# Strip-wise token transfers and reordered ends of the attention stage in a MetaFormer layer

### Which function is being tuned?

```python
x = x + conv(_ln_c(x))            # x: (8 images, 128 channels, 56, 56), f32
t = to_tokens(x)                  # (8, 3136, 128)
t = t + ffn(_ln_t(t))             # spectral filters: causal FFT convolution over the channel-mixed tokens
# _ln_c, _ln_t: (v - mean) / sqrt(var + eps) over the 128 channels of a pixel
# conv: q, k, v = xw @ W_qkv + b for 7 x 7 windows of 8 x 8 pixels
#       logit = mean(q) . mean(k) between windows, top 4 windows of each
#       attn  = softmax(q k^T) over the 4 x 64 pixels of those windows, 8 heads of 16
#       out   = (attn v + depthwise3x3(v)) @ W_o + b_o
```

### What does the change do?

- Tokens go out and come in by strip: a strip's store waits for its residual, its load for its store and for its centring matmul in the second norm. Image 0 is loaded by seven transfers too, ahead of the constants.
- In the last steps of the second norm, PE, ACT and DVE take up strips 0 and 1 of the next image's first norm. The rest starts behind DFT matmul 3 (`LAG` 4 to 3) and takes 7 steps instead of 9.
- The first output projection and residual stand ahead of the last window's values and sums.
- Key projections run one strip ahead of the queries, on PE and DVE.
- The first window's scores and maxima stand ahead of the wait for, and the copy of, the last strip's value tokens.

The bodies of the norm step's parts are those of before, taken out into functions, with waits counted over the whole run.

```diff
-        NGROUP, LAG = 16, 4
+        NGROUP, LAG = 16, 3
 # SyncE
-                def load_image(b):
-                    sp.wait_ge(normed, 14 * b + FREE)
-                    alone(sp)
-                    sp.wait_ge(x2_stored, 16 * b + 16 * FREE)
-                    sp.dma_start(xs[:], x_d[bass.ds(b, 1)].rearrange("a c t -> (a c) t")).then_inc(x_loaded, 16)
-
-                load_image(0)
+                def load_strip(b, k):
+                    g = 7 * (b - 1) + k
+                    if b:
+                        sp.wait_ge(centre_ready, 14 * b - 7 + k + 1)
+                        sp.wait_ge(x2_stored[g % 2], 16 * (g // 2 + 1) + 16 * FREE)
+                    sp.dma_start(image(xs, k), image(x_d[b], k)).then_inc(x_loaded[k], 16)
+
+                def store_strip(b, k):
+                    g = 7 * b + k
+                    sp.wait_ge(x2_ready, g + 1)
+                    sp.wait_ge(x2_stored[g % 2], 16 * (g // 2) + 16 * FREE)
+                    sp.dma_start(image(x2_d[b], k), image(xs, k)).then_inc(x2_stored[g % 2], 16)
+
+                for k in range(NW):
+                    load_strip(0, k)
...
-                    sp.wait_ge(x2_ready, 7 * b + 7)
-                    sp.dma_start(x2_d[bass.ds(b, 1)].rearrange("a c t -> (a c) t"), xs[:]).then_inc(x2_stored, 16)
-                    if not final:
-                        load_image(b + 1)
+                    for k in range(NW + 1):
+                        if k < NW:
+                            store_strip(b, k)
+                        if k and not final:
+                            load_strip(b + 1, k - 1)
 # TensorE
+                    def keys(k):
+                        if k >= 2:
+                            pe.wait_ge(k_done, 7 * b + k - 1)
+                        nc.tensor.matmul(ps[:, 2 * (k % 2) + 1, 0:ROW], wqkv[:, C:2 * C], image(xn, k), start=True, stop=True).then_inc(k_ready, 1)
+
+                    keys(0)
                     for k in range(NW):
...
-                        nc.tensor.matmul(ps[:, p, 0:ROW], wqkv[:, 0:C], xk, start=True, stop=True).then_inc(qk_ready, 1)
-                        nc.tensor.matmul(ps[:, p + 1, 0:ROW], wqkv[:, C:2 * C], xk, start=True, stop=True).then_inc(qk_ready, 1)
+                        nc.tensor.matmul(ps[:, p, 0:ROW], wqkv[:, 0:C], xk, start=True, stop=True).then_inc(q_ready, 1)
+                        if k + 1 < NW:
+                            keys(k + 1)
...
-                    pe.wait_ge(vt_done, 28 * b + 28)
-                    pe.wait_ge(v_done, 7 * b + 7)
                     for k in range(NWIN + 2):
                         if k < NWIN:
                             scores(b, k)
+                        if k == 0:
+                            pe.wait_ge(vt_done, 28 * b + 28)
+                            pe.wait_ge(v_done, 7 * b + 7)
+                        if k == NWIN + 1:
+                            project(b, 0)
...
-                    pe.wait_ge(o_evac, NWIN * b + NWIN + 2)
-                    project(b, 0)
-                    for k in range(NW + 2):
+                    for k in range(NW):
                         if k + 1 < NW:
                             project(b, k + 1)
                         norm_step(b, 1, k)
+                    if not final:
+                        centre_strip(b + 1, 0, 0)
+                    variance(b, 1, NW - 1)
+                    spread(b, 1, NW - 2)
+                    if not final:
+                        centre_strip(b + 1, 0, 1)
+                        variance(b + 1, 0, 0)
+                    spread(b, 1, NW - 1)
...
-                        if not final and LAG <= q < LAG + NW + 2:
+                        if not final and LAG <= q < LAG + NW:
                             if q == LAG:
-                                pe.wait_ge(x_loaded, 16 * b + 32)
-                            norm_step(b + 1, 0, q - LAG)
+                                centre_strip(b + 1, 0, 2)
+                                variance(b + 1, 0, 1)
+                                spread(b + 1, 0, 0)
+                            else:
+                                norm_step(b + 1, 0, q - LAG + 2)
 # ScalarE
-                    for k in range(NW + 1):
+                    for k in range(NW):
                         norm_step(b, 1, k)
+                    if not final:
+                        square(b + 1, 0, 0)
+                    deviation(b, 1, NW - 1)
+                    if not final:
+                        centre_out(b + 1, 0, 0)
+                        square(b + 1, 0, 1)
+                        deviation(b + 1, 0, 0)
+                        centre_out(b + 1, 0, 1)
 # VectorE
+                    maxima(b, 0)
                     spread_tokens(b, NW - 1)
...
                     for k in range(NWIN + 3):
-                        if k < NWIN:
+                        if 0 < k < NWIN:
                             maxima(b, k)
+                        if k == NWIN + 2:
+                            residual(b, 0)
                         if k >= 3:
                             inverse_sum(b, k - 3)
...
-                    residual(b, 0)
                     for k in range(NW + 2):
                         if k + 1 < NW:
                             residual(b, k + 1)
                         norm_step(b, 1, k)
+                    if not final:
+                        invert(b + 1, 0, 0)
```

More of the change, by code:

```diff
@@ L207, in attention_and_dft @@
         ps = ctx.enter_context(nc.psum_tensor("ps", [C, 8, 512], F32))
-        consts_loaded, x_loaded, ready0, x2_stored = map(sem, ("consts_loaded", "x_loaded", "ready0", "x2_stored"))
+        consts_loaded, ready0 = map(sem, ("consts_loaded", "ready0"))
+        x_loaded = [sem(f"x_loaded{k}") for k in range(NW)]
+        x2_stored = [sem("x2_stored0"), sem("x2_stored1")]
         centre_ready, centered, squared, var_ready, std_ready, inverted, spread_ready, normed = map(
             sem, ("centre_ready", "centered", "squared", "var_ready", "std_ready", "inverted", "spread_ready", "normed"))
-        qk_ready, vv_ready, q_done, k_done, v_done, vt_done, sums_done, xsum_done, sums_ready = map(
-            sem, ("qk_ready", "vv_ready", "q_done", "k_done", "v_done", "vt_done", "sums_done", "xsum_done", "sums_ready"))
+        q_ready, k_ready, vv_ready, q_done, k_done, v_done, vt_done, sums_done, xsum_done, sums_ready = map(
+            sem, ("q_ready", "k_ready", "vv_ready", "q_done", "k_done", "v_done", "vt_done", "sums_done", "xsum_done", "sums_ready"))
         logit_ready, topk_step, route_stored, route_loaded = map(
@@ L260, in _ @@
             def _(sp):
-                for s in (x2_stored, route_stored, *u_stored):
+                for s in (*x2_stored, route_stored, *u_stored):
                     sp.sem_inc(s, 16 * FREE)
-                def load_image(b):
-                    sp.wait_ge(normed, 14 * b + FREE)
-                    alone(sp)
-                    sp.wait_ge(x2_stored, 16 * b + 16 * FREE)
-                    sp.dma_start(xs[:], x_d[bass.ds(b, 1)].rearrange("a c t -> (a c) t")).then_inc(x_loaded, 16)
-                load_image(0)
+                def load_strip(b, k):
[11 more added lines that the diff above has]
+                    load_strip(0, k)
                 loads = [
@@ L325, in _ @@
                 whole_image(NIMG - 1, True)
-                sp.wait_ge(x2_stored, 16 * NIMG + 16 * FREE)
+                for s in range(2):
+                    sp.wait_ge(x2_stored[s], 16 * len(range(s, 7 * NIMG, 2)) + 16 * FREE)
                 for s in range(2):
@@ L390, in _, with centre_strip @@
                 pe.wait_ge(ready0, 10)
+                def centre_strip(b, which, k):
+                    n = 14 * b + 7 * which + k
+                    if which:
+                        pe.wait_ge(x2_ready, 7 * b + k + 1)
+                    else:
+                        pe.wait_ge(x_loaded[k], 16 * b + 16)
+                    if n >= 1:
+                        pe.wait_ge(centered, n)
+                    nc.tensor.matmul(ps[:, 2, 0:ROW], centre_mat[:], image(xs, k), start=True, stop=True).then_inc(centre_ready, 1)
@@ new lines, in variance @@
+                def variance(b, which, k):
+                    n = 14 * b + 7 * which + k
+                    pe.wait_ge(squared, n + 1)
+                    if n >= 1:
+                        pe.wait_ge(std_ready, n)
+                    for j in range(4):
+                        last = nc.tensor.matmul(ps[32 * j:32 * j + 32, 3, 0:QT], qmean[:], sq[:, n % 2, j * QT:(j + 1) * QT],
+                                                start=True, stop=True)
+                    last.then_inc(var_ready, 1)
@@ new lines, in spread @@
+                def spread(b, which, k):
+                    n = 14 * b + 7 * which + k
+                    if which and k == 0:
+                        pe.wait_ge(o_evac, NWIN * b + NWIN + 2)
+                    pe.wait_ge(inverted, n + 1)
+                    pe.wait_ge(normed, n + FREE)
```

(96 more changed lines are left out.)

### Where does the old version spend its time?

The page is one execution under the profiler, slowest core; times in us unless marked ns, Lnnn a source line. Parts: engine busy times, 40 slices in busy tenths (PEclk is TensorE's granted clock), DMA queues, the critical chain, the costliest instruction groups (busy, mean ns, idle before and its releaser), DMA issues. The chain is left out here.

```text
span 3278.4 us, 149972 instructions
## 1 busy us (share of the span) xinstructions
PE 3038.6 (93%) x63612; PEld 2326.7 (71%) x63612; DVE 2250.3 (69%) x4158; ACT 2018.6 (62%) x4288; POOL 853.7 (26%) x2721
## 2 busy tenths in 40 slices
PE   6999999989989989989899857999999999999898
PEld 3765756746747747657657514888888888888798
DVE  4877867867868868768778648666666666666344
ACT  5866867858858758768668547555555555555210
POOL 3632623604505405315225200111111111111000
PEclk9999999999999999999999977999999999999899
DMA  1221221221222122122212272232323323232698
GB/s 39 49 67 59 49 76 50 49 80 46 48 81 45 41 84 48 38 87 49 65 59 49 65 122 62 71 87 86 87 83 88 88 84 90 85 87 82 153 253 256
DMA packets 210051, 261.44 MB, mean 80 GB/s; under 512 B 28617, under 2 KB 187797, under 8 KB 201051
## 3 DMA queue, kind: packets, MB, share of 16 engines
q1 hardware_dynamic: 209371, 251.71, 28.6%
HBM read 122.17 MB, written 78.08 MB: 61 GB/s over the span
## 5 line engine op out<-in xcount | busy, mean ns | idle before, releaser
L1351 DVE COPY gf<-psb 128x512 f32<-128x512 f32 x800 | 515.6, 686 | 321.9 <-PE psb L1183 313.2
L595 ACT ACTIVATE shared<-ps,nmax 128x256 f32<-128x256 f32 x1568 | 616.0, 476 | 191.8 <-DVE nmax L688 190.4
L1290 ACT ACTIVATE gf<-psb 128x512 f32<-128x512 f32 x800 | 435.6, 595 | 441.1 <-PE psb L1183 440.9
L688 DVE TENSOR_REDUCE nmax<-ps 128x2 f32<-128x512 f32 x784 | 505.4, 686 | 174.7 <-PE ps L432 173.6
L346 POOL COPY ksel<-kT 128x64 f32 x1568 | 321.9, 247 | 621.3 <-DVE kT L769 585.2
L1183 PEld LDWEIGHTS psb<-vcur,ms 114*128 114x128 bf16 x12800 | 400.6, 98 | 80.7 <-issue 77.9
L1183 PE MATMUL psb<-vcur,ms 114*128 114x64 bf16 x12800 | 444.9, 193 | 9.4 <-issue 8.3
L444 PE MATMUL ps<-ident,shared 128*128 128x128 f32 x3136 | 440.2, 284 | 8.8 <-ACT probT L604 5.7
L444 PEld LDWEIGHTS ps<-ident,shared 128*128 128x128 f32 x3136 | 344.7, 143 | 145.6 <-issue 136.5
L604 ACT ACTIVATE probT<-ps 128x512 f32<-128x512 f32 x784 | 431.8, 619 | 3.0 <-PE ps L444 3.0
L358 POOL COPY vsel<-vtok 64x256 f32 x784 | 320.3, 434 | 434.9 <-PE ps L460 429.7
(11 more groups left out here) (132 smaller groups left out, 3633.8 us busy)
## 6 DMA issues: line engine op xcount, KB each, us to landing
vsel<-vtok SPq DMA_DIRECT2D x784, 64.0 KB, 2.0
spectrum_scratch<-shared SPq DMA_DIRECT2D x32, 792.0 KB
product_scratch<-zst SPq DMA_DIRECT2D x99, 256.0 KB, 3.3
xin<-spectrum_scratch SPq DMA_DIRECT2D x49, 512.0 KB, 5.4
mix<-const_part_join_dram SPq DMA_DIRECT2D x49, 512.0 KB, 4.8
yin<-product_scratch SPq DMA_DIRECT2D x48, 384.0 KB
xs<-in_x_dram SPq DMA_DIRECT2D x8, 1568.0 KB, 6.7
x_scratch<-xs SPq DMA_DIRECT2D x8, 1568.0 KB, 5.2
```

What stands on the lines that cost most here:

```text
L595: nc.scalar.activation(prob[:, w % 2, hp, :], ps[:, hp, 0:TOPK * WT], ACT.Exp, bias=nmax[:, w % 2, hp:hp + 1]).then_inc(exp_done, 1)
L688: nc.vector.tensor_reduce(nmax[:, w % 2, 2 * a:2 * a + 2], ps[:, 2 * a:2 * a + 2, 0:TOPK * WT], AX.X, ALU.max, negate=True).then_inc(max_d ...
L1290: nc.scalar.activation(dst, src, ACT.Copy).then_inc(g_evac1, 1)
L1351: nc.vector.tensor_copy(dst, src).then_inc(g_evac0, 1)
```

### What were the times without the change?

| | before |
|---|---|
| median of 3 executions | 3281.91 us (3273.21 to 3283.76) |
| the profiled execution's own time | 3280.25 us |
| its span in the profile | 3278.4 us |
| PE busy | 3038.6 us, 93% |
| DVE busy | 2250.3 us, 69% |
| ACT busy | 2018.6 us, 62% |
| mean granted clock of TensorE | 0.967 |
| image 1, second norm's stretch 444 to 463 us | PE busy 16.58 of 19.00 us |
| image 1, stretch 463 to 479 us (end of the norm, transposes, first DFT) | PE busy 11.45 of 16.00 us |
| image 1, stretch 479 to 505 us (DFT with the next norm) | PE busy 24.28 of 26.00 us |
| image 2, stretch 505 to 528 us (projection) | PE busy 20.52 of 23.00 us |
| image loads issued at | 1.05, 239.67, 470.14, 702.78, 933.82, 1166.04, 1399.02, 1631.74 us |

### Faster or slower?

Run time went down by 1.1%.

| | before | after |
|---|---|---|
| median | 3282.29 us | 3245.79 us (3242.21 to 3253.47, 4 runs) |
| ratio to before | | 0.9893 (95% interval 0.9873 to 0.9912) |
| the profiled execution's own time / span | 3280.25 / 3278.4 us | 3246.25 / 3244.5 us |
| mean granted clock | 0.967 | 0.970 |

What follows compares the result with a forecast made beforehand. TensorE was taken as close to full where the change acts, so only its idle gaps could be won. 15 + 14 + 6 - 2.5 = 32 us gave about 3250 us, with some returning as waits 3253 us, between 3237 and 3272.

Steps and rivals of the forecast that it cites:

- two norm steps fewer beside the DFT: Next image's first norm beside the DFT: two steps fewer save 2.5 us, net 2.1 us, seven times: 15 us.
- a longer drain: End of the second norm: the matmuls moved into TensorE's idle gaps there lengthen that chain, charged 0.4 us.
- an earlier second norm: Start of the second norm: centring directly follows the last values, about 1.8 us saved, eight times: 14 us.
- earlier scores: First scores no longer wait 1.99 us for the last value tokens; 0.8 us counted, eight times: 6 us saved.
- a later start: Kernel start: six more load issues of about 0.42 us ahead of the constants cost 2.5 us.
- the strips: Token transfers by strip: they bring nothing themselves, being early enough that nothing waits.
- The feared way to a slower kernel: Second norm's end: next image's work holds it up two rounds of 2.2 us; 16 us added, 3298 us; slower 0.05.

### Why the time came out near the prediction, and which steps of it failed

The prediction was 3253 us, by four terms: two norm steps fewer beside the DFT less a longer drain (15 us), an earlier second norm (14 us), earlier scores (6 us), a later start (2.5 us lost). The measured time is 3245.79 us. Direction and range hold, but that the sum came so near is in part luck. The two largest gains were put too high, by 7.3 and by some 3 to 6 us, the start was charged 2.5 us that it did not cost, and the largest single effect, 12.9 us, was left out.

**The main cause** is that three pieces of the next image's first norm, two centrings and one variance, fill TensorE's gaps in the drain of the second norm, its last steps, in which little else is left for TensorE. With that filling alone undone the changed kernel took 3272.38 us beside 3285.18 for the kernel before, a ratio of 0.9954 where the whole change has 0.9893: 20 us, over half of the 35 saved. It acts in two ways. The transposes behind the drain are shorter, because TensorE's clock no longer falls, and the DFT has less norm work beside it. In one trace of each kernel these give 13.9 and 11.0 us, and the longer drain takes 2.4 us back.

**Left out: TensorE's clock.** The prediction costed the drain's gaps as idle time to be used and took the transposes behind them as they were. But the thin drain also lowers the granted clock. In the kernel before, it is 0.57 to 0.72 in three stretches that hold the transposes of an image. From the first transpose to the first DFT matmul the 8 images together take 51.2 us, and 38.3 after the change. The 12.9 us were shown to be the clock, not the moved work and not the DMA: spare matmuls in the same gaps of the kernel before, whose result nobody reads, bring the clock to 1.00, the 51.2 us to 36.1 (in the last image too, whose drain the change leaves empty), and the kernel about 19 us down (ratio 0.9941, interval 0.9917 to 0.9965), while the 1.6 MB load still runs beside the transposes at 266 GB/s. In the changed kernel with the drain empty again the clock is 0.60 with no transfer beside the transposes. The sign was in the trace of before: the 32 transposes took 5.39 us in one image, and from 5.13 to 6.54 in others, though the work never differs. The Trainium skill, in "TensorE: Matmul & The Clock Gate", section "A second HAM failure mode: psum-queue depth-cycling", tells of a bf16 kernel that cycles through PSUM banks, in which TensorE pauses briefly between groups of matmuls so often that its clock swings between half and full rate. The trace agrees for this f32 kernel: no single gap of image 1's drain was longer than 1.51 us, and the clock fell behind it.

**Mis-sized: two steps fewer beside the DFT.** The prediction took the mean of nine steps, 2.2 us, less a bare DFT matmul's 0.96, twice: 2.5 us an image. (The 19.9 us that it divided by nine hold eight DFT matmuls and not nine, which would have made the term larger still.) The stretch from the first DFT matmul to the next image's sums went from 28.39 to 26.54 us, 1.85 us, in five images; in two more it was 27.89, as the clock fell there. That makes 10.2 us in all, where the term had 17.5. What leaves the stretch is two centrings and one variance. By starts in the timeline before, these take 0.85 and 0.33 us, so 2 x 0.85 + 0.33 = 2.0 us:

```profile
490.22 0.92 PE L399 MATMUL ps<-xs,centre_mat 128*128 128x448 f32 x2
491.07 0.40 PE L405 MATMUL ps<-sq,qmean 128*32 128x112 f32 x8
491.40 0.49 PE L414 MATMUL ps<-rstd,qspread 32*128 32x112 f32 x8
...
500.46 0.49 PE L414 MATMUL ps<-rstd,qspread 32*128 32x112 f32 x8 [0.47 <-DVE rstd L678]
```

The wait ahead of the last spread, 0.47 us here, grew to 0.84 us in image 1. The mean step held a spread as well, and none of the seven spreads was moved. The drain's lengthening was charged right: 0.4 us an image, measured 2.8 us in all.

**Mis-sized: the earlier centring.** The gap from the last values to the first centring did shrink as forecast, by 1.9 us, but the first projection now runs between the last windows' values and delays them, which the sum forgot: from the last scores to the centring in image 1 the stretch goes from 9.8 to 8.6 us. Over the 8 images it goes from 80.0 to 69.0 us, but 3.2 of these 11.0 us are two pauses of TensorE among the last values before the change (1.86 us in one image, 1.34 in another), which the trace puts down to no other engine. Putting that projection and its residual back cost 9.5 us by the ratios (3262.13 us, ratio 0.9922) and 7.9 us in this stretch, where the term said 14.

**Not shown: the earlier scores.** In image 2 they begin 1.6 us earlier, but TensorE then waits 2.72 us for the last value tokens behind the first window, where it had waited 1.99 ahead of it and 1.38 for the exponentials behind it. From this image's window sums to its first values it is 31.06 us, where it had been 31.10. Over the 8 images this stretch is 247.0 to 250.9 us in the four traces with the early scores and 252.0 to 257.5 in the four without; with the windows behind it the two groups overlap, so that a gain of the kernel is not shown. With the old order put back the kernel took 3252.93 us, 0.04% by the ratios. Both the 6 us of the prediction and nothing at all lie within the uncertainty of these ratios.

**Wrong: the later start.** Six more issues ahead of the constants were to cost 2.5 us. The constants are issued 2.8 us later, but ScalarE is held until 14.1 us by GpSimd's fill of the value buffer, and the first matmul starts at 16.66 us in both kernels. TensorE's first wait, which ScalarE's small constants end, should have been followed one step further back.

**Right: the strips.** With only the strips left of the change the ratio to before is 1.0003 (0.9989 to 1.0017).

The feared way to a slower kernel, the drain held up by two rounds on one PSUM bank, did not come: in image 1 the centring at 462.94 us waits 0.65 us for ScalarE's copy, in time that was idle before.

### What carries over to other kernels?

A chain across engines that leaves TensorE short gaps can cost more than the gaps. Look at the granted clock of what follows them, and compare the duration of one fixed group of matmuls over all repetitions: here its spread, 5.13 to 6.54 us, was the clock's. Work moved out of a full stretch saves the time of the very instructions that leave it, not a mean step. Before charging a delayed load, follow the first instruction's wait back to the engine that really ends last.

### What did the runs show of the hardware?

The clock fell behind pieces of work in which the longest single pause of TensorE was 1.51 us and it was busy for more than half of the time (4.33 of the 8.00 us from 462 to 470 in image 1 of the kernel before, all at a granted clock of 1.00); the loss came after, in the transposes:

```profile
462.00:470.00 8.00, 4.33 (x60) 2.05 (x58) 5.45 (x9) 2.80 (x7) 0.00 (x0) 1.00 0.48 201
470.00:475.50 5.50, 5.39 (x32) 5.01 (x32) 2.53 (x5) 1.79 (x3) 0.00 (x0) 0.69 0.76 265
```

It is not the same every time. Of the seven filled drains of the changed kernel none was followed by slow transposes, nor with the scores' order put back. With the first projection put back one was, and with a spare matmul ahead of the last spread beside the DFT one was: 5.40 us for the 32 transposes in both, where the others take 3.73 or 3.74. The tail of the DFT, the matmuls behind the next image's last norm step, lost 1.35 us in two images of seven in the changed kernel and in one with the first projection put back. It lost 1.35, 2.93 and 2.95 us in three with the scores' order put back, and nothing in any with the spare matmul ahead of it; yet that last kernel's time was the changed kernel's (3253.43 us, ratio 0.9888). In the drain, three spare matmuls an image, about 2.4 us of work that nobody reads, gained 19 us in all.
